# A two-layer attention kernel: packed gates, joined experts, another beginning and order, and the split of each group's shift on another engine

## What was changed

Six things change together.

- The two steps that split a group's shift into bf16 parts (`tensor_copy` and `tensor_tensor` of 128x32) run on GpSimd; VectorE keeps the reduction ahead of them and waits for the split of the group before.
- The hidden layer of the gates is made for two batches in one bank: four matmuls with 32 output rows each, in four column strips of TensorE. The second gate weight becomes a block matrix, so that one matmul gives the logits of four 512-token halves. Batch 3 is left out of the ordered list here.
- The experts follow in the same block. Their first batch starts when the items of the list are done; batch 3's last turn, gate and logits are placed behind its experts 3, 4 and 5. Gates are picked in two turns: batches 0 to 2, then batch 3.
- In the first preparation the projection of v is placed ahead of the stores, and further x steps, those of batch 1, ahead of the first rows. The later stores of k's parts are issued by SyncE in place of ScalarE. GpSimd writes the constant rows of k group by group.
- `LINES`, the interleaving of all items, is made anew.
- bg1 and wg2 are loaded four times each, in strips, by SyncE at a later place.

```diff
 LINES = (
-    "xxxxxxxxxxxxxxxxxxxxxxwwwxxxxxxxxxxxxxxxxxrxxxxxxxrrrrrrrrrrrrrrrrrrrHrrr",
-    "uuuruxxuruuruvuuxvuvruruxuvcruuruvruxruurvuruxrxuruxxuruvHuxxruruvuruxxruuvruruxxruwr",
+    "xxxxxxxxxxxxxxxxxxxxxxxxxxxxxwwwxxxxxxxxxxxrxxxxxxxrrrrrrrrrrrrrrrrrrrHrrr",
+    "uuuruxxuruuruvuuxvuvruruxuvcruxruruvuruxruuxvruruuxxruuxruruvuxHuuvruruxxruuvruw",
...
-    "uruvuvruuruvcruuuvOuHuuvurruvuuruvcuruurvuruvuruuruvruruuvruuuuruvruuuwr",
+    "uuvruuvruruuvcruuurvuuOruuvvruuuvcruruuvruruuvruuxxuuuvuHuruvuuuvruruwv",
...
-    "uuvuvuuvcuuuvOuuuvvuuuvcuuuvuuuuvuuuuvuuuuvuuuuvuuuxxvvvcOxxxxxxxxxxxxxxxxxxx",
+    "uvvuuuvcuuuvOxuuuuuuuuuuvuvxuuvcuuuvxuvuuxvuuvuuxuuvuuuuxxvvvcOxxxxxxxxx",
 )
@@ preparation(0, 0) @@
-        ... + [("part", which, step) ...] + stores + [v0, v1]
+        ... + [("part", which, step) ...] + [v0, v1] + stores
@@ steps_between @@
-    last = mixing(1, B - 1)
-    hidden = [[("gate", b, 0), ("gate", b, 1)] for b in range(B)]
-    logits = [("logits", b) for b in range(B)]
-    steps += hidden[0] + last[:7] + [logits[0]] + hidden[1] + [logits[1]] + hidden[2] + last[7:]
-    steps += [logits[2]] + hidden[3] + [logits[3]]
+    last = mixing(1, B - 1)[:-2]
+    steps += [("gate", 0), ("gate", 1)] + last[:2] + [("logits", 0), ("logits", 1)] + last[2:]
...
+LATE_TURN, LATE_GATE, LATE_LOGITS = 3, 4, 5
+LATE = B - 1
+GATE_BATCHES = ((0, 1), (2,))
@@ tensor @@
+            def gate_hidden(batches, bank):
+                for c in range(2 * len(batches)):
+                    done = nc.tensor.matmul(m.psum[G * c:G * (c + 1), bank, :], m.wg1[:, :],
+                                            m.xn_t_all[:, batches[c // 2], c % 2 * BANK:(c % 2 + 1) * BANK],
+                                            start=True, stop=True, tile_position=(0, G * c))
+                return done
+
+            def gate_logits(batches, buf, bank):
+                rows = 2 * G * batches
+                for t in range(4):
+                    done = nc.tensor.matmul(m.psum[:, bank, 4 * E * t:4 * E * t + 2 * E * batches], m.gate_g[0:rows, buf, t * P:(t + 1) * P],
+                                            m.wg2[0:rows, 0:2 * E * batches], start=True, stop=True)
+                return done
...
+            pe.wait_ge(bank_read, past(len(UNIT_AT_ORDER)))
+            pe.wait_ge(out_copied, past(2 * GROUPS_ALL))
+            pe.wait_ge(ring_read, past(len(RING)))
+            for j in range(HJ):
+                hidden_half(0, 0, j)
+            for e in range(E):
+                if e == LATE_TURN:
+                    pe.wait_ge(normalised, past(2 * at_norm(3, LATE) + 2))
+                    bank = pair_of(e)
+                    for half in (0, 1):
+                        for t in range(4):
+                            done = nc.tensor.transpose(m.psum[:, bank + half, t * P:(t + 1) * P], m.xn[:, 4 * half + t, :], ident)
+                        done.then_inc(late_filled, 1)
+                elif e == LATE_GATE:
+                    pe.wait_ge(late_read, past(2))
+                    bank = pair_of(e)
+                    gate_hidden((LATE,), bank).then_inc(late_filled, 1)
+                elif e == LATE_LOGITS:
+                    pe.wait_ge(late_read, past(3))
+                    bank = pair_of(e)
+                    gate_logits(1, 0, bank).then_inc(late_filled, 1)
+                hidden(0, e + 1)
+                if e in LATE_STEPS:
+                    pe.wait_ge(late_read, past(LATE_STEPS[e]))
+                if e > 1:
+                    pe.wait_ge(mixed, past(e - 1))
+                expert(0, e)
...
@@ scalar @@
                 elif item == ("rows", 0):
                     act.wait_ge(first_stored, past(STORES))
-                    act.wait_ge(m.own, 5)
+                    act.wait_ge(m.own, OWN_FIRST)
                     load_rows(m, act, 0, rows_loaded, (1,))
-                    first_stores(m, act, 1, slice(GH, HEADS), stored)
@@ gpsimd @@
-                if kind == "unit":
+                if kind == "score" and item[2] == len(SCORES) - 1:
+                    n = item[1]
+                    both = m.low[:, :].rearrange("p (h e i) -> p e h i", h=PAIRS, e=2)
+                    pool.wait_ge(max_step, past(2 * n + 1))
+                    if n > 0:
+                        pool.wait_ge(ring_read, past(RING_NUMBER["shift", n - 1] + 1))
+                    nc.gpsimd.tensor_copy(m.shift[:, :, 0], both).then_inc(max_step, 1)
+                    pool.wait_ge(max_step, past(2 * n + 2))
+                    nc.gpsimd.tensor_tensor(m.shift[:, :, 1], both, m.shift[:, :, 0], ALU.subtract).then_inc(shift_ready, 1)
+                elif kind == "unit":
@@ vector @@
             def shifts(n, number):
                 low = m.low[:, :]
-                both = m.low[:, :].rearrange("p (h e i) -> p e h i", h=PAIRS, e=2)
                 dve.wait_ge(ring_read, past(number + 1))
+                if n > 0:
+                    dve.wait_ge(shift_ready, past(n))
                 nc.vector.tensor_reduce(low, m.block_max[:, n % 2].rearrange("p h e a i k -> p (h e a i) k"), axis=AX.X, op=ALU.max,
                                         negate=True).then_inc(max_step, 1)
-                dve.wait_ge(max_step, past(2 * n + 1))
-                nc.vector.tensor_copy(m.shift[:, :, 0], both).then_inc(max_step, 1)
-                dve.wait_ge(max_step, past(2 * n + 2))
-                nc.vector.tensor_tensor(m.shift[:, :, 1], both, m.shift[:, :, 0], ALU.subtract).then_inc(shift_ready, 1)
...
+            dve.wait_ge(values_done, past(NB * GROUPS_ALL))
+            dve.wait_ge(bank_read, past(len(UNIT_AT_ORDER)))
+            move_logits(0, LATE, 0)
+            pick_gates(0, LATE, 0, 1)
```

More of the change, by code:

```diff
@@ L171, in preparation @@
     if (layer, b) == (0, 0):
-        return steps + [q0, q1, k0, k1] + [("part", which, step) for step in range(4) for which in (0, 1)] + stores + [v0, v1]
+        return steps + [q0, q1, k0, k1] + [("part", which, step) for step in range(4) for which in (0, 1)] + [v0, v1] + stores
     return steps + [q0, q1, split(0, 0), k0, split(0, 1), k1, split(0, 2), v0, split(0, 3), v1, split(1, 0), split(1, 1),
@@ L694, in _ @@
                 elif kind == "logits":
-                    b = item[1]
-                    pe.wait_ge(bank_read, past(UNIT_AT_ORDER["gate", b, 1] + 1))
+                    pe.wait_ge(bank_read, past(UNIT_AT_ORDER["gate", item[1]] + 1))
                     bank = unit_bank(item)
-                    for t in range(TT):
-                        done = nc.tensor.matmul(m.psum[:, bank, t * E:(t + 1) * E], m.gate_g[:, t * P:(t + 1) * P], m.wg2[:, :],
-                                                start=True, stop=True)
@@ L702, in _, with hidden, hidden_half @@
-                    done.then_inc(bank_filled, 1)
+                    gate_logits(len(GATE_BATCHES[item[1]]), item[1], bank).then_inc(bank_filled, 1)
+            def hidden(b, e):
+                for j in range(HJ):
+                    pe.wait_ge(gelu_done, past(GELUS * b + HJ * (e - 1) + j + 1))
+                    hidden_half(b, e, j)
+            def hidden_half(b, e, j):
+                for half in (0, 1):
+                    done = nc.tensor.matmul(m.psum[:, 2 * j + half, :], m.w_in[:, e % E, j * P:(j + 1) * P],
+                                            m.xn_t_all[:, b + e // E, half * BANK:(half + 1) * BANK], start=True, stop=True)
+                done.then_inc(hidden_made, 1)
@@ new lines, in expert @@
+            def expert(b, e):
+                bank = 4 + 2 * (e % 2)
+                pe.wait_ge(gelu_done, past(GELUS * b + HJ * (e + 1)))
+                for t in range(TT):
+                    for j in range(HJ):
+                        done = nc.tensor.matmul(m.psum[:, bank + t // 4, (t % 4) * P:(t % 4 + 1) * P],
+                                                m.hidden[:, 2 * (e % 2) + j, t * P:(t + 1) * P], m.w_out[:, e, j, :],
+                                                start=(j == 0), stop=(j == HJ - 1))
+                done.then_inc(expert_made, 1)
@@ L704, in _, with one_batch @@
+            def one_batch(b, last):
+                for e in range(E):
+                    if not (last and e == E - 1):
+                        hidden(b, e + 1)
+                    pe.wait_ge(mixed, past(E * b + e - 1))
+                    expert(b, e)
+            with pe.Fori(1, B - 1) as b:
+                one_batch(b, False)
+            one_batch(B - 1, True)
         @block.scalar
@@ new lines, in gelu, with exponentials @@
+            def gelu(b, e):
+                for j in range(HJ):
+                    act.wait_ge(hidden_made, past(GELUS * b + HJ * e + j + 1))
+                    nc.scalar.activation(m.hidden[:, 2 * (e % 2) + j, :], m.psum[:, 2 * j:2 * j + 2, :].rearrange("p a b -> p (a b)"),
+                                         ACT.Gelu).then_inc(gelu_done, 1)
+            def exponentials(first, last, turn):
+                act.wait_ge(logits_moved, past(turn + 1))
```

(80 more changed lines are left out.)

279 lines of the change are left out of this document (145 added, 134 removed).

## The computation

```python
# x: (4, 1024, 128), fp32; B = 4 batches, T = 1024 tokens, 16 heads of 8
x = x + attn0(layernorm(x))          # causal attention, W_qkv, W_out
x = x + ffn0(layernorm(x))           # inverse FFT of (FFT(x) @ w_freq), real part, + bias: one 128x128 matrix
x = x + attn1(layernorm(x))          # causal attention, one 8x8 Wq, Wk, Wv for all heads, Wu, bu
x = x + moe(layernorm(x))

def moe(xt):                          # 4096 tokens, E = 8 experts, H = 256, G = 32, K = 2
    g = gelu(xt @ wg1 + bg1)          # exact gelu
    probs = softmax(g @ wg2)
    gates = probs kept at its top 2, 0 elsewhere
    h = gelu(einsum('nd,edh->enh', xt, w_in))
    return einsum('ne,end->nd', gates, einsum('enh,ehd->end', h, w_out))
```

## The kernel as it stood

| | before |
|---|---|
| time, median of 3 (range) | 1204.84 us (1204.25 to 1209.23) |
| profiled execution: its time, its span | 1204.83 us, 1203.1 us |
| mean granted TensorE clock | 0.976 |
| busy: TensorE (PE) | 1122.7 us, 93% |
| busy: VectorE (DVE) | 901.9 us, 75% |
| busy: ScalarE (ACT) | 770.6 us, 64% |
| busy: GpSimd (POOL) | 401.8 us, 33% |

### Profiler output for the unedited kernel

How to read it: one execution, slowest core, us unless ns; L and a number is a source line. 1 busy time by engine, 2 the same in 40 slices (tenths; PEclk the granted TensorE clock), 3 DMA queues, 4 the chain that set the end, 5 groups by cost and what they waited for, 6 DMA issues and landing times. The chain is left out here.

```text
span 1203.1 us, 26830 instructions
## 1 busy us (share of the span) xinstructions
PE 1122.7 (93%) x9927; PEld 542.4 (45%) x9927; DVE 901.9 (75%) x1461; ACT 770.6 (64%) x1398; POOL 401.8 (33%) x667
## 2 busy tenths in 40 slices
PE   4579899999999999999999999999999799999997
PEld 2224343333444344434434434433343367777776
DVE  7689898988989899988998999998892262233233
ACT  3137687877777777777777787887878543223322
POOL 3405351526545545562573522242252000000000
PEclk9669999999999999999999999999999999999999
DMA  3412421111311021011113110111100000000000
GB/s 114 134 47 55 123 81 28 29 29 46 89 29 28 28 81 28 28 56 55 30 35 97 29 29 28 28 36 43 32 2 2 1 1 1 17 0 17 0 19 18
DMA packets 36120, 47.35 MB, mean 39 GB/s; under 512 B 8864, under 2 KB 16160, under 8 KB 36000
## 3 DMA queue, kind: packets, MB, share of 16 engines
q1 hardware_dynamic: 34716, 44.43, 13.0%
q10 hardware_dynamic: 1284, 1.33, 0.4%
HBM read 30.53 MB, written 14.68 MB: 38 GB/s over the span
## 5 line engine op out<-in xcount | busy, mean ns | idle before, releaser
L710 ACT ACTIVATE probs<-psum 128x512 f32<-128x512 f32 x1152 | 614.3, 604 | 205.5 <-PE psum L563 203.4
L925 DVE TENSOR_REDUCE block_max<-psum 128x8 f32<-128x1024 f32 x576 | 670.6, 1217 | 69.1 <-PE psum L531 65.8
L563 PE MATMUL psum<-q_rows,k_rows 50*128 50x512 bf16 (+3 forms) x1536 | 323.2, 328 | 16.8 <-ACT probs L710 11.1
L586 PE MATMUL psum<-probs,vg 128*32 128x512 f32 (+3 forms) x3072 | 327.1, 501 | 5.9 <-POOL probs L852 3.0
L852 POOL TENSOR_SCALAR_AFFINE_SELECT probs<-probs 128x512 f32<-128x512 f32 (+1 forms) x320 | 174.0, 548 | 433.6 <-ACT probs L710 430.5
L531 PE MATMUL psum<-k_rows,q_rows 48*128 48x128 bf16 (+2 forms) x2560 | 262.1, 266 | 12.5 <-DVE block_max L925 10.5
L531 PEld LDWEIGHTS psum<-k_rows,q_rows 48*128 48x128 bf16 x2560 | 116.1, 95 | 162.6 <-DVE block_max L925 79.4
L563 PEld LDWEIGHTS psum<-q_rows,k_rows 50*128 50x128 bf16 x1536 | 106.7, 94 | 171.6 <-ACT probs L710 126.0
L1191 DVE SCALAR_TENSOR_TENSOR x<-psum,probs,x 128x128 f32 x256 | 69.1, 343 | 144.4 <-PE psum L1109 144.0
L1131 ACT ACTIVATE probs<-psum 128x1024 f32<-128x1024 f32 x64 | 65.5, 1024 | 151.5 <-PE psum L1096 151.5
L1109 PEld LDWEIGHTS psum<-w_out,probs 128*128 128x128 f32 x1024 | 119.2, 192 | 14.8 <-issue 12.9
(11 more groups left out here) (111 smaller groups left out, 625.9 us busy)
## 6 DMA issues: line engine op xcount, KB each, us to landing
k_rows<-k_split SPq DMA_DIRECT2D x378, 32.0 KB
q_rows<-q_split SPq DMA_DIRECT2D x63, 96.0 KB
q_split<-parts SPq DMA_DIRECT2D x21, 256.0 KB
k_split<-parts SPq DMA_DIRECT2D x21, 256.0 KB
q_rows<-q_split SPq DMA_DIRECT2D x63, 64.0 KB
out<-x SPq DMA_DIRECT2D x4, 512.0 KB, 3.2
q_rows<-q_split SPq DMA_DIRECT2D x63, 32.0 KB
q_rows<-shift_t SPq DMA_DIRECT2D x64, 8.0 KB
```

The costliest lines, as they stand in the source:

```text
L563: done = nc.tensor.matmul(m.psum[:, bank, col:col + w], m.k_rows[rows_of(e, True), buf, pair, kb * P:(kb + 1) * P], m.q_rows[rows_of(e, Tr ...
L586: done = nc.tensor.matmul(m.psum[32 * hh:32 * hh + 32, OUT_BANK, q0 % BANK:q0 % BANK + w], m.vg[:, n % 2, kb, hh, :], m.probs[:, (n * len( ...
L710: nc.scalar.activation(out, m.psum[rows, UNIT_AT[number % UNIT_DEPTH], 0:columns], function, **more).then_inc(bank_read, 1)
L925: nc.vector.tensor_reduce(out, blocks, axis=AX.X, op=ALU.max).then_inc(ring_read, 1)
```

## A guess before measuring

TensorE was taken to bound the kernel nearly everywhere (93% busy), idle for long only at the beginning and the seam. Terms of -6, -2 and -12 us took 1204.8 us to 1185 us, range 1174 to 1197.

## On the chip

The edit saved 2.6% of the run time.

| | before | after |
|---|---|---|
| time, median of 4 runs each in this comparison (range) | 1207.03 us (1204.25 to 1209.82) | 1175.10 us (1173.16 to 1177.25) |
| ratio after to before, 95% interval | | 0.9736 (0.9702 to 0.977) |
| span of the profiled execution | 1203.1 us | 1174.1 us |
| mean granted TensorE clock | 0.976 | 0.974 |
| busy: TensorE, VectorE, GpSimd | 1122.7, 901.9, 401.8 us | 1107.2, 885.2, 415.1 us |

What follows compares the result with a forecast made beforehand.

Steps and rivals of the forecast that it cites:

- the middle: Stretch of shifted units: the two split steps leave VectorE, and the remade order may win or lose some waits; -2 us.
- the beginning: Before the first scores: with v and batch 1 ahead of the row loads, scores start when the rows land; -6 us.
- the end: Seam between list and experts: joined, experts start at about 956, less about 3 us for batch 3's late work; -12 us.
- The step that failed: Attention stretch: VectorE waits 53.4 us for TensorE, so it was held no bound of its own; -2 us there.
- The fear of the slow side: Shift's split queues on GpSimd, TensorE stands 1 us or more in each of 32 groups; about 1212 us, slower 0.04.

## Review

### Why the prediction was right in its verdict and its end, and too small in the middle

The forecast was 1185 us (1174 to 1197), 20 us faster, as 6 us of the beginning, 2 us of the middle and 12 us of the end; the kernel took 1175.1 us against 1207.0 us, at the lower edge of the range. The medians differ by 31.9 us and the spans of the two traces by 29.0 us: 4.0, 13.9 and 11.1 us.

**The main cause of what was measured is less work on VectorE in the attention stretch together with a remade order that uses it (13.9 us), and beside it the packed gates and the joined experts (11.1 us).** With only the split put back on VectorE, in the new order, the kernel took 1188.6 us, 13.5 us more than the changed one. The stretch from ScalarE's first exponential to the last output copy took 872.3 us before and 858.4 us after. Its length in four kernels that have the new beginning and end and differ only in the order and in which engine splits the shift:

| stretch, us (time of the kernel, us; TensorE at its lower clock level in the stretch, us) | split on VectorE | split on GpSimd |
|---|---|---|
| old order | 878.4 (1196.75; 23.5) | 876.6 (1193.52; 24.1) |
| new order | 872.5 (1188.57; 33.6) | 858.4 (1175.10; 18.2) |

The split on GpSimd is worth 1.8 us of the stretch in the old order and 14.0 us in the new one. The new order is worth 18.2 us with the split on GpSimd and 6.0 us with it on VectorE. About 3 us of either order figure is a smaller wait for one transfer of the shift (6.2 or 5.9 us of TensorE's waiting in the old order, 3.2 or 3.1 us in the new). How much of the rest belongs to the order is open: with ten weight loads moved out of that transfer's way, and nothing else, the old order with the split on VectorE came down to 868.4 us, 4.1 us below the new order with its loads in place.

**A part of these differences comes through TensorE's clock.** At its lower level (1.2 in place of 2.4 GHz) 3.4 us of matmuls cost 1.55 us in one trace, 0.45 us for each us. So of the 14.0 us that the split is worth in the new order at most 7.0 go with the 15.3 us more at the lower level. All four executions with the split on VectorE in the new order had a mean clock of 0.969 to 0.971, those of the changed kernel 0.973 to 0.976, so this comes with the edit; why, no run shows. Without the clock's part at least 7 us of the 14.0 are left, against some 2 us in the old order, so that the two halves of the change still need each other.

**The step that failed: VectorE waits 53.4 us for TensorE in that stretch, so it was taken to be no bound of its own, and the middle was put at -2 us.** The number is right and the conclusion wrong. A wait told only that VectorE stood still at those places, and not that its work was free at the others. TensorE fills a pair of banks with scores, VectorE takes 1.2 us for their maxima, and TensorE's later items, shifted units too, stand behind the next scores in its list; that this is the way by which VectorE's work reaches TensorE is a reading of the program and not shown by a run. With two spare steps of 128x32 put on VectorE behind each reduction, while the split that is used stayed on GpSimd, VectorE's busy time in the stretch rose by 11.0 us (737.74 to 748.74) and the stretch by 10.3 us; the kernel took 1186.5 us. With the split itself back on VectorE it rose by 14.7 us (737.74 to 752.43) and the stretch by 14.0 us. So in the new order nearly as much time comes back in the stretch as is put on VectorE, at most 4.3 of the 10.3 us through the lower clock, although VectorE waits 56.8 us for TensorE in the changed kernel's trace too, as long as before. In the old order 17.8 us of VectorE's work (754.59 against 736.77) were worth 1.8 us, 10%. The likely reason, not tried, is that there the items wait at places set for a slower VectorE; the longer wait for the shift's transfer, which both kernels in the old order have, may hide a part of the gain as well. What the removed work is worth is thus not a property of the work, and the forecast should have given it a range, from nothing to all of the 12.1 us cast and the 7 us subtraction.

Where TensorE's part of it lies: of the stretch's 13.9 us, half is less idle time of TensorE (32.3 to 25.4 us, as length less busy time: 872.34 - 840.08 and 858.45 - 833.07) and half less busy time, 7.0 us, for the same matmuls.

```profile
75.30:947.64 872.34, 840.08 (x8333) 345.83 (x8329) 754.31 (x997) 679.26 (x1294) 379.17 (x649) 0.99 0.15 42
```

The clock is not the reason here: the changed kernel stood 18.2 us of the stretch at the lower level, the kernel before 12.9 us. The mean of one matmul is unchanged (382 and 383 ns for the 50x512 ones), so more of them must overlap in the trace. What makes them overlap, the new interleaving of score and unit matmuls for one, was not tried. The waits of TensorE in the stretch, before and after (us in total, times, longest):

```profile
PE psum L563 <- ACT probs L710: 11.1, 29, 0.6
PE psum L586 <- POOL probs L852: 3.0, 12, 0.5
PE psum L540 <- DVE shift L938: 2.7, 2, 1.4
```

```profile
PE psum L586 <- ACT probs L816: 5.0, 14, 0.7
PE psum L586 <- DMA q_rows<-shift_t: 4.4, 5, 3.2
PE psum L609 <- ACT out_t L849: 3.6, 19, 0.2
```

TensorE's waits for the exponentials fall from 11.1 to 5.0 us; its wait for the split is gone. A longer one, 3.2 us at once for a transfer of the shift (2.3 us before), stands in the change's own debt.

**The fear of the slow side did not come true.** The strongest way to a slower kernel was that the split queues behind GpSimd's other work and TensorE stands for 1 us or more in each group. The time given for it, 1212 us, does not follow from its own terms: 32 groups at 1 us on top of 1185 us are 1217 us, and the same loss again in other waits would be more. In the changed kernel GpSimd waited 237.4 us in all for VectorE's reductions, over 32 groups, so it mostly stood ready when one came, and the two steps take 209 and 245 ns there. TensorE's wait for the split, 2.7 us before, is no longer among its waits.

**Beginning: right in direction, 4.0 us and not 6, and not only by the mechanism named.** The rows ahead of the forecast do not give the time at which the rows of q and k land, so its 6 us had no source. The argument was that ScalarE stands 12.3 us behind its stores and row loads before it evacuates v, and that the scores could start as soon as the rows land. In the changed kernel v is evacuated at 25.12 and not at 39.12, but ScalarE still stands 8.76 us behind a store and row loads before it moves batch 1's normalised tokens, and batch 1's projections, which fill TensorE from 35.60 to 42.3, are still ahead of the first scores. A part of the gain came from elsewhere, unseen in the forecast: before, a VectorE step of 8 elements per partition took 2.96 us because GpSimd was writing constant rows (7.06 us of memsets, ended at 10.19, the step at 10.22). The change writes them in pieces, and the step takes 0.17 us. With the memsets put back in one piece the step took 3.53 us, the first scores came 1.55 us later (45.11 against 43.56), the first exponential 1.5 us later, and the kernel took 1178.9 us; of those 3.8 us only these 1.5 are shown to be the memset's, since a further 1.5 came from a lower granted TensorE clock at the seam (0.66) in that execution. The other 2.5 us of the beginning were not told apart by a run: v ahead of the stores, batch 1 ahead of the rows and the moved stores came together. The Trainium skill, GPSIMD Engine Reference, section Specifications, says that GpSimd's SBUF interfaces are shared with VectorE, with contention for VectorE instructions in a 2-port performance mode or with two SBUF inputs. The trace before the change agrees as far as it goes: beside the memsets eight BATCH_NORM_STATS2, with one SBUF input, took 1.65 us, and 1.65 us again for the next batch at 16.52 without a memset beside them, while the `tensor_scalar` from SBUF to SBUF stood until the memsets had ended. Whether that instruction ran in a 2-port mode no run shows.

**End: right, 11.1 us for 12.** The forecast was that the experts could start right behind the last mix's addition, some 15 us earlier, and that batch 3's turn, gate and logits would then cost them 3 us. From the last output copy to the experts' first matmul it took 23.2 us and takes 9.0, and that matmul comes 0.26 us after the addition, against 15.4 us before. The part behind it grew by 3.1 us, and the three late steps take 3.15 us of TensorE there. That the two agree so well is in part luck: before, 3.4 us of that part (from 972.23) were at the lower clock level, beside the last two or three microseconds that either trace has there. No run took the packing or the joining back alone, so their shares of the end are open. Gates and logits take 6.0 us of TensorE (3.0 and 3.0) in place of 15.4 us (7.6 and 7.8). The Trainium skill, TensorE: Matmul & The Clock Gate, section Part 3, says that matmuls which fill only part of the array run concurrently when they are given their own tiles of it. The trace agrees: the hidden layers of the gates, 16 matmul records in both kernels at a mean of 596 and 599 ns each, took 7.6 us before and 3.0 us after.

**What the change costs itself.** Eight small loads of the gate weights and two large ones of the expert weights are issued by SyncE right ahead of group 2's shift, which then takes 4.01 us to issue (1.49 us before) and leaves TensorE 3.2 us without work. Right behind that wait TensorE stood 6.83 us at its lower clock level; the kernel before has no such time there. In the old order with the split on VectorE the wait is 5.9 us and the time at the lower level 13.65 us. With all ten loads behind the shift both are gone, the stretch falls from 878.4 to 868.4 us and the time from 1196.75 to 1187.68 us. Whether the small or the large loads hold the queue is open: in the kernel before, which had the large ones there alone, the shift came 4.4 us behind the last of them in place of 1.7 or 0.8 us. How much of the 9.1 us the changed kernel itself would gain was not tried.

### What to carry to other kernels

An engine's waiting time does not tell that its work is free: in a loop where two engines hand buffers to each other, added spare work tells it (here 11.0 us of it on VectorE cost 10.3 us), and the answer holds for one order only. Work that left VectorE paid here once the list was laid out again, and hardly before: 1.8 us against 14.0 us. Look at the granted clock next to every such difference, as up to half of those 14.0 us may have come through it. And look at what stands ahead of a small urgent transfer in its queue; ten loads moved behind it gave 9.1 us.

### What the runs showed of the hardware that was not expected

- A `tensor_scalar` of 128x8 on VectorE took 2.96 and 3.53 us while GpSimd wrote 32x4096 memsets, and ended within 0.05 us of them; without them it took 0.17 us.
- Two 8 KB transfers issued 0.8 to 1.7 us behind the start of a large weight load's issue, with eight tiny loads ahead of that one, took 4.01 to 4.99 us to issue on SyncE's queue. Issued 4.4 us behind it, without the tiny loads, they took 1.49 us, and ahead of all these loads 1.42 us.
- After TensorE had had gaps of 0.7 to 0.9 us between short groups of matmuls at the seam, it was at its lower clock level for 3.4 us in one trace and at the higher one throughout in that of nearly the same kernel; the sixteen matmuls of the last mix took 3.60 and 2.05 us.
- Among executions of the kernel before, those at a mean clock of 0.978 took 1202.9 to 1204.3 us and those at 0.969 took 1209.8 to 1210.5 us: about 7 us go with 0.009 of the clock.
- Of the 32 casts of 128x32 on VectorE before the change the median took 0.18 us and the longest 2.07 us, so more than half of the 12.1 us counted for them was not the usual cost of the step.
